# Stacking copies on a second queue, late weights moved, last tails on VectorE, expert norm ahead, in a four-layer attention kernel

**Profiler page.** One profiled execution on the slowest core, in us unless ns is written; L12 is line 12 of the kernel. 1 busy time (PEld: TensorE's weight loads), 2 busy tenths in 40 slices (PEclk: granted clock), 3 DMA queues, 4 the chain that ended last, 5 costly groups with the idle time before them and its releaser, 6 DMA issues.

```text
span 5218.0 us, 122447 instructions
## 1 busy us (share of the span) xinstructions
PE 4649.3 (89%) x47748; PEld 2159.8 (41%) x47748; DVE 4096.4 (79%) x8574; ACT 3573.0 (68%) x4867; POOL 1649.4 (32%) x2335
## 2 busy tenths in 40 slices
PE   4799999999999688877999999999999999999997
PEld 2244444444443467762333333333333433333333
DVE  4698888888887344437888888888898888888884
ACT  2377777777777344433777777777787777777776
POOL 4334444444341100023323233332313232323321
PEclk9799999999999799997999999999999999999998
DMA  2211211211211111111212212121221212112110
GB/s 66 66 54 50 69 53 49 69 54 47 64 38 43 54 57 56 53 48 54 64 50 68 56 54 65 53 70 48 61 66 48 68 43 60 55 44 63 39 53 7
DMA packets 347979, 284.41 MB, mean 55 GB/s; under 512 B 52775, under 2 KB 303866, under 8 KB 347404
## 3 DMA queue, kind: packets, MB, share of 16 engines
q1 hardware_dynamic: 345096, 276.05, 18.6%
q10 hardware_dynamic: 2308, 0.54, 0.1%
HBM read 86.98 MB, written 26.11 MB: 22 GB/s over the span
## 4 chain that ended last, share of the span: by engine, by line
PE 37%; DVE 7%; ACT 5%; issue 4%; SPq 1%; POOL 0%; DMA 0%; ACTq 0%; POOLq 0%; DVEq 0%
PE pb_obank L1122 14%; PE pb_dbank L1135 8%; PE pb_aunit L1098 6%; DVE pb_c_maxs L797 6%; ACT pb_probs L879 5%; PE pb_aunit L1182 2%; PE pb_aunit L1172 1%; PE pb_dbank L1189 1%; PE pb_aunit L1215 1%; PE pb_aunit L1209 1%; PE pb_aunit L1199 1%; PE pb_aunit L1161 1%; PE pb_aunit L1106 1%; DVE pb_c_mbf L807 0%; PE pb_aunit L1143 0%
## 5 line engine op out<-in xcount | busy, mean ns | idle before, releaser
L797 DVE TENSOR_REDUCE pb_c_maxs<-pb_dbank 128x1 f32<-128x512 f32 (+1 forms) x3584 | 2046.8, 627 | 336.9 <-PE pb_dbank L1135 318.1
L879 ACT ACTIVATE pb_probs<-pb_aunit 128x1024 f32<-128x1024 f32 (+1 forms) x1792 | 1760.6, 1024 | 309.8 <-PE pb_aunit L1098 250.8
L797 DVE TENSOR_REDUCE pa_c_maxs<-pa_dbank 128x1 f32<-128x512 f32 (+1 forms) x1792 | 1028.5, 627 | 180.1 <-PE pa_dbank L1135 166.2
L879 ACT ACTIVATE pa_probs<-pa_aunit 128x1024 f32<-128x1024 f32 (+1 forms) x960 | 937.3, 1023 | 192.8 <-PE pa_aunit L1098 158.8
L1122 PE MATMUL pb_obank<-pb_probs,kept_vaug 128*9 128x256 f32 x13312 | 946.3, 381 | 4.9 <-ACT pb_probs L879 2.4
L1135 PE MATMUL pb_dbank<-kept_kst,kept_qst 62*128 62x512 bf16 (+1 forms) x4096 | 770.3, 341 | 114.0 <-DVE pb_c_maxs L797 92.4
L1098 PE MATMUL pb_aunit<-kept_qst,kept_kst 64*128 64x256 bf16 x6144 | 578.3, 272 | 70.0 <-ACT pb_probs L879 48.1
L1135 PEld LDWEIGHTS pb_dbank<-kept_kst,kept_qst 62*128 62x128 bf16 x4096 | 229.1, 93 | 665.8 <-DVE pb_c_maxs L797 483.3
L1122 PE MATMUL pa_obank<-pa_probs,kept_vaug 128*9 128x256 f32 x6656 | 467.1, 381 | 1.3 <-ACT pa_probs L879 0.8
L1135 PE MATMUL pa_dbank<-kept_kst,kept_qst 62*128 62x512 bf16 (+1 forms) x2048 | 403.1, 346 | 46.9 <-DVE pa_c_maxs L797 21.9
L1122 PEld LDWEIGHTS pb_obank<-pb_probs,kept_vaug 128*9 128x9 f32 x13312 | 243.8, 89 | 372.1 <-issue 202.8
(11 more groups left out here) (505 smaller groups left out, 6257.3 us busy)
## 6 DMA issues: line engine op xcount, KB each, us to landing
kept_kst<-kept_keys SPq DMA_DIRECT2D x576, 200.1 KB
kept_cin<-in_ctx SPq DMA_DIRECT2D x37, 768.0 KB
context_turned<-moe_ct SPq DMA_DIRECT2D x16, 800.5 KB
kept_qst<-pb_c_qsp SPq DMA_DIRECT2D x384, 32.0 KB
kept_turned<-context_turned SPq DMA_DIRECT2D x16, 400.5 KB
kept_turned<-context_turned SPq DMA_DIRECT2D x16, 400.0 KB
pa_z_qst<-pa_z_qsp SPq DMA_DIRECT2D x192, 32.0 KB
pa_z_kst<-pa_z_ksp SPq DMA_DIRECT2D x192, 32.0 KB
```

Of the source, the lines that this page charges most:

```text
L797: dve.tensor_reduce(dst, dbank[N % RING_D][:, 0:cnt * width].rearrange("p (s c) -> p s c", s=cnt), AX.X, ALU.max).then_inc(d_free, 1)
L879: act.activation(probs[u % RING_P][0:rows].rearrange("p a i q -> p (a i q)"), src[0:rows, :], ACT.Exp, scale=HD ** -0.5).then_inc(a_free, 1)
```

**Old kernel.**

| what | us |
|---|---|
| median of 3 runs | 5217.85 (5217.83 to 5220.52) |
| the profiled execution, its time | 5219.81 |
| its span in the profile | 5218.0 |
| busy, TensorE / VectorE / ScalarE / GpSimd | 4649.3 / 4096.4 / 3573.0 / 1649.4 |
| TensorE busy in the stretch 120 to 160 / 160 to 200 | 20.85 / 27.22 of 40 |
| TensorE busy in 400 to 600 | 187.68 of 200 |
| TensorE busy in 1700 to 1760 | 28.77 of 60 |
| TensorE busy in 2300 to 2400 | 55.02 of 100 |
| TensorE busy in 5180 to 5218 | 13.61 of 38 |
| `pb`, weights of the later layers, issued by SyncE's queue | 2337.40 to 2346.19 |
| `pb`, split of the first keys done on GpSimd (L1018) | 2349.50 |
| `pb`, first keys' copies (`kst`, L720) issued | 2354.21 to 2366.92 |
| `pa`, first keys split on GpSimd (L1018) | 41.41 |

**Reference program.**

```python
def block(x, ctx, mod):            # layers 0 and 3, 16 heads of width 8
    sh, sc, gate_a, sh2, sc2, gate_m = mod
    h = ln(x) * (1 + sc) + sh
    x = x + gate_a * (attend(h @ Wq + bq, h @ Wk + bk, h @ Wv + bv) @ Wo + bo)
    c = ln(ctx) or ctx             # 1601 keys
    x = x + attend(ln(x) @ Wqc + bqc, c @ Wkc + bkc, c @ Wvc + bvc) @ Woc + boc
    h = gelu((ln(x) * (1 + sc2) + sh2) @ W1 + b1)
    return x + gate_m * (h @ W2 + b2)

def experts(x, bank, anchor):      # layer 1
    nx = ln(x) * gamma + beta
    ev = softmax((nx @ Wq) @ (bank @ Wk).T * s) @ (bank @ Wv)
    ...                            # router, three experts, gate
    return x + g * (routed @ out_w + out_b)

x = block(x, ...); x = experts(x, ...); x = x + cross(x, ...); x = block(x, ...)
```

**Modification.**

1. ScalarE's queue issues the 12 query copies of the first batches (`pa`: `c` 0 and `z` 0 to 3; `pb`: `c` 0 and 1); SyncE's queue keeps the key copies. ScalarE issues them at the place of `kq` in its own sequence, after waiting for the split.
2. The transfers of the later layers' weights are issued after the first `kq` instead of before it. What VectorE and TensorE do with them moves from ahead of the first `M` to a new step `w` ahead of the first second-half `Rt`. The buffers they pass through are now those of the MLP (`z`, `hg`) instead of those of the exponentials.
3. In `pb` the steps ahead of the first `kq` are sorted: context, norm, keys, then transposes and queries.
4. In the last batch of a `c` stream the steps after `proj`, `h` and `fc2` run on VectorE instead of GpSimd.
5. The first expert norm runs inside `pa`, after the last `ln2`, and VectorE's `bias_parts` of the expert phase moves from batch 0 to batch 2.

```diff
+OPENING = {"ldx": 0, "ldc": 0, "lda": 0, "cs": 0, "ca": 0, "ctx": 1, "ln": 2, "k": 3, "xt": 4, "q": 5}
...
+    first_kq = next(j for j, (tok, _, _) in enumerate(PROG) if tok[0] == "kq")
+    if len(first) > 1:
+        PROG[:first_kq] = sorted(PROG[:first_kq], key=lambda e: OPENING.get(e[0][0], 6))
+    first_rt = next(j for j, (tok, _, _) in enumerate(PROG) if tok == ("Rt", 1))
+    PROG.insert(first_rt, (("w",), PROG[first_rt][1], 0))
...
             for j, (tok, s, i) in enumerate(PROG):          # SyncE
-                if j == first_kq:
+                if j == first_kq + 1:
                     constants()
...
-                    sp.wait_ge(s.q_sp, i + 1)
-                    for t in range(6):
-                        for par in range(2):
-                            lo = par * ROWS
-                            sp.dma_start(s.qst[w][lo + t:lo + K_ROWS:6, :, :], s.qsp[lo:lo + ROWS, Q_PART[t], :]).then_inc(s.q_st, 16)
+                    if (s.key, i) not in by_act:
+                        ...
                     sp.wait_ge(s.k_sp, i + 1)
...
+                elif k == "kq" and (s.key, i) in by_act:     # ScalarE
+                    wait(act, s.filled, s.fills)
+                    if i >= 2:
+                        act.wait_ge(a_full, last_score(s, i - 2))
+                    act.wait_ge(s.q_sp, i + 1)
+                    for t in range(6):
+                        for par in range(2):
+                            lo = par * ROWS
+                            act.dma_start(s.qst[i % 2][lo + t:lo + K_ROWS:6, :, :], s.qsp[lo:lo + ROWS, Q_PART[t], :]).then_inc(s.q_st, 16)
...
+                if k == "w":                                 # VectorE
                     weights()
+                    N = nd[tok, s.key, i]
+                    dve.wait_ge(d_full, N + 1)
+                    for j, o in enumerate(late):
+                        dve.tensor_copy(o.w.bq[:], dbank[N % RING_D][:, 2 * j:2 * j + 1])
+                        ins = dve.tensor_copy(o.w.bk[:], dbank[N % RING_D][:, 2 * j + 1:2 * j + 2])
+                    ins.then_inc(d_free, 1)
...
+                elif k == "w":                               # TensorE
+                    N = nd[tok, s.key, i]
+                    wait(pe, d_free, N - RING_D + 1)
+                    pe.wait_ge(apart, 1)
+                    for j, o in enumerate(late):
+                        pe.matmul(dbank[N % RING_D][:, 2 * j:2 * j + 1], o.w.browp[:, 0, :], one[:], start=True, stop=True)
+                        ins = pe.matmul(dbank[N % RING_D][:, 2 * j + 1:2 * j + 2], o.w.browp[:, 1, :], one[:], start=True, stop=True)
+                    ins.then_inc(d_full, 1)
...
+    def last_of(s, i):
+        return s.has_ctx and i == len(s.items) - 1
...
+                elif k == "proj" and last_of(s, i):          # VectorE; GpSimd: "... and not last_of(s, i)"
+                    residual(dve, tok, s, i, spec, spec.w)
+                elif k == "h" and last_of(s, i):
+                    gelu_cube(dve, tok, s, i, spec, spec.w)
+                elif k == "fc2" and last_of(s, i):
+                    mlp_residual(dve, tok, s, i, spec, spec.w)
...
+        def gelu_cube(eng, tok, s, i, spec, w):              # the three former GpSimd steps; the other two likewise
+            ...
+            eng.tensor_tensor(s.hg, s.z, s.z, ALU.mult).then_inc(s.g_p, 1)
+            eng.wait_ge(s.g_p, 3 * j + 1)
+            eng.tensor_scalar(s.hg, s.hg, 4 * GELU_CUBE, 1.0, ALU.mult, ALU.add).then_inc(s.g_p, 1)
+            eng.wait_ge(s.g_p, 3 * j + 2)
+            eng.tensor_tensor(s.hg, s.hg, s.z, ALU.mult).then_inc(s.g_p, 1)
...
+                if tail is not None and k == "ln2" and s.has_ctx and i == len(s.items) - 1:
+                    dve.wait_ge(kept.moe_x, 16)
+                    expert_stats(dve, kept, kept.moe_xin, kept.moe_ln[0], 0)    # VectorE
...
+                    expert_norm(pool, kept, kept.moe_xin, mhalf[:, 0:QT], 0)    # GpSimd
...
-                if k == "ln":                                # expert phase, VectorE
+                if k == "ln" and n:
...
-                    if n == 0:
+                    if n == 2:
                         bias_parts()
...
-                if k == "ln":                                # expert phase, GpSimd
+                if k == "ln" and n:
```

More of the change, by code:

```diff
@@ L165, in __init__ @@
         self.moe_acols, self.moe_rrow = part(N_COLS), part(EXPERTS)
+        self.moe_xn = part(QT * D).rearrange("p (t d) -> p t d", d=D)
+        self.moe_st, self.moe_ag = part(QT * 6).rearrange("p (t d) -> p t d", d=6), part(QT * 2).rearrange("p (t d) -> p t d", d=2)
+        self.moe_rs = [part(QT) for _ in range(3)]
+        self.moe_ln = [sem(f"moe_{n}") for n in ("ln_stats", "ln_small", "x_ln")]
         self.first_x, self.moe_in, self.moe_x, self.moe_c, self.moe_cols = (sem(n) for n in ("first_x", "moe_consts", "moe_x", "moe_c", "moe_cols"))
@@ L504, in merge_maxima, with attention_phase @@
     return out
-def attention_phase(nc, nm, kept, early, first, tail, streams, cols_d, rows_d, late_x, fill_late, places):
+OPENING = {"ldx": 0, "ldc": 0, "lda": 0, "cs": 0, "ca": 0, "ctx": 1, "ln": 2, "k": 3, "xt": 4, "q": 5}
+def attention_phase(nc, nm, kept, early, first, tail, by_act, streams, cols_d, rows_d, late_x, fill_late, places):
     PROG = merge_maxima(stage_list(streams, late_x, places))
+    first_kq = next(j for j, (tok, _, _) in enumerate(PROG) if tok[0] == "kq")
[3 more added lines that the diff above has]
+    PROG.insert(first_rt, (("w",), PROG[first_rt][1], 0))
     na, nd, ns, nv, no, out_before, values_before = {}, {}, {}, {}, {}, {}, {}
@@ L564, in attention_phase @@
         probs = [sb(f"probs{i}", [P, 2, 2, NQ]) for i in range(RING_P)]
-        raw, raw_row, row = (probs[i][:].rearrange("p a i (b d) -> p (a i b) d", d=D) for i in range(3))
+        raw, raw_row = (sb(f"{streams[0].key}_{n}", [P, MC, NQ])[:].rearrange("p c (b d) -> p (c b) d", d=D) for n in ("hg", "z"))
+        row = raw[:, 4:8, :]
         if early is not None:
@@ L612, in attention_phase @@
                 s.xn2, s.x2t = sb(f"{m}_xn2", [P, QT, D]), sb(f"{m}_x2t", [P, NQ])
-                s.z, s.hg = sb(f"{m}_z", [P, MC, NQ]), sb(f"{m}_hg", [P, MC, NQ])
+                s.z, s.hg = (t.rearrange("p (c b) d -> p c (b d)", b=2) for t in (raw_row, raw))
                 s.x2a, s.x2 = sb(f"{m}_x2a", [P, QT, D]), sb(f"{m}_x2", [P, QT, D])
@@ L644, in attention_phase, with residual, mlp_residual @@
         N_CONSTS = sum(8 + (4 if spec.mlp else 0) for spec in late)
+        def residual(eng, tok, s, i, spec, w):
+            eng.wait_ge(a_free, a_done(tok, s, i))
+            eng.wait_ge(s.x_res, s.res_to[i + 1] * 16)
+            eng.tensor_tensor(s.x1a[:], s.x1a[:], w.bo_rows[:].unsqueeze(1).to_broadcast([P, QT, D]), ALU.add).then_inc(s.d_lin, 1)
+            eng.wait_ge(s.d_lin, s.lin_to[i] + 1)
+            if spec.gate is not None:
+                eng.tensor_tensor(s.x1a[:], s.x1a[:], s.gate[:].unsqueeze(1).to_broadcast([P, QT, D]), ALU.mult).then_inc(s.d_lin, 1)
+                eng.wait_ge(s.d_lin, s.lin_to[i] + 2)
+            wait(eng, s.d_x2, s.mlp_to[i])
+            if i and not s.items[i - 1][0].mlp:
+                eng.wait_ge(s.x_out, 16 * i)
+            eng.tensor_tensor(s.x1[:], s.x1a[:], s.xres[:], ALU.add).then_inc(s.d_x1, 1)
+        def gelu_cube(eng, tok, s, i, spec, w):
+            j = s.mlp_to[i]
+            eng.wait_ge(a_free, a_done(tok, s, i))
+            if j:
+                eng.wait_ge(a_full, a_done(("fc2",), s, i - 1))
+            eng.tensor_tensor(s.hg, s.z, s.z, ALU.mult).then_inc(s.g_p, 1)
[3 more added lines that the diff above has]
+            eng.tensor_tensor(s.hg, s.hg, s.z, ALU.mult).then_inc(s.g_p, 1)
+        def mlp_residual(eng, tok, s, i, spec, w):
+            j = s.mlp_to[i]
+            eng.wait_ge(a_free, a_done(tok, s, i))
+            eng.tensor_tensor(s.x2a[:], s.x2a[:], w.b2_rows[:].unsqueeze(1).to_broadcast([P, QT, D]), ALU.add).then_inc(s.d_lin2, 1)
+            eng.wait_ge(s.d_lin2, 2 * j + 1)
+            eng.tensor_tensor(s.x2a[:], s.x2a[:], s.dgate[:].unsqueeze(1).to_broadcast([P, QT, D]), ALU.mult).then_inc(s.d_lin2, 1)
+            eng.wait_ge(s.d_lin2, 2 * j + 2)
+            wait(eng, s.x_out, 16 * i)
+            eng.tensor_tensor(s.x2[:], s.x2a[:], s.x1[:], ALU.add).then_inc(s.d_x2, 1)
         @block.sync
@@ L771, in weights @@
                     ins = set_apart(dve, w.browp[:, 1, :], w.brow[:, 1, :])
[L772 to L778, removed]
+                ins.then_inc(apart, 1)
             dve.memset(one[:], 1.0)
             dve.memset(obank[:], 0.0).then_inc(ones_set, 1)
-            for j, (tok, s, i) in enumerate(PROG):
-                if j == first_m:
+            for tok, s, i in PROG:
+                k, (spec, n) = tok[0], s.items[i]
+                if k == "w":
                     weights()
-                k, (spec, n) = tok[0], s.items[i]
-                if k == "M":
```

(54 more changed lines are left out.)

32 lines of the change are left out of this document (9 added, 23 removed).

**Effect.** The kernel now needs 0.53% less time.

The changed kernel takes 5189.88 us, the median of four runs (5187.15 to 5193.0), against 5217.84 us (5213.69 to 5220.52) for the kernel before in the same session: 28.0 us less, a ratio of 0.9947 with a 95% interval of 0.993 to 0.9965.

The account below looks back on a forecast made before the run. TensorE and VectorE were taken to bound the unchanged middles of the attention phases, so gains come at seams where TensorE stands still. Terms 23, 7, 8 and 5 sum to 43 us, taken as 40: 5178 us, 8 in 10 between 5163 and 5196.

Parts of the forecast that it names:

- 3 taken off beforehand: Whole kernel: the terms sum to 43 us but 40 was taken, since shifted starts will meet other waits.
- The opening of the first attention phase: Start of `pa`: query and key copies issued side by side on two queues, less the weight step; 23 us gained.
- The first batch: `pa`'s opening: keys no longer queue behind 8.00 us of query copies, so first maxima come about 8 us sooner.
- The next two: `pa`'s next two batches: only 3 and 4 us kept, as ScalarE stands in its queue while exponentials wait.
- The first cross batch and the self batch behind it: `pa`, where the first cross batch waits 20.62 us: its keys and the self batch behind ahead by some 10 us.
- The 2 us taken off for the weight step: `pa`'s opening: the moved weight step costs VectorE and TensorE about 2 us.
- The opening of the second attention phase: Start of `pb`: context first, so the key split ends sooner; 9 to 10 gained, 3 given back, sum 7 us.
- gain of 9 to 10: `pb`'s opening: keys, issued behind weights and 7.94 us of query copies, split about 5 us sooner; 9 to 10 us gained.
- The tails: Ends of both attention phases: VectorE's product takes 1.23 us against GpSimd's 2.34; about 4 us each, 8 together.
- The expert phase: Expert phase: the norm's wait goes and bias parts no longer delay the context's moves; 5 us gained.
- the wait for the norm: Expert phase: this wait of 3.67 us goes, within the term of 5 us.
- The way to the other side: All seven stackings: ScalarE holds its queue 8 us, exponentials late, 56 us lost against 43 gained, 5231 us; slower given 0.04.

**Why the forecast direction held, and where its sum failed.**

The kernel became 28.0 us faster (5217.84 to 5189.88), where 40 had been forecast (5178, range 5163 to 5196). The main cause is the second queue. With all query copies put back on SyncE's queue, and everything else of the change kept, the kernel took 5207.6 us: 17.7 of the 28.0 us were gone, by the traces 12.1 in the opening of the first attention phase and 4.5 in that of the second. Behind it come the tails (back on GpSimd, the kernel took 5198.2, 8.3 more, in one run) and the expert phase's bias parts (back at batch 0, 5194.45, 4.6 more, in one run). The moved weight step (in which VectorE and TensorE prepare the weights of the later layers) works against them: put back at the opening it makes the kernel faster still, 5183.0. These differences overlap and needn't add up to 28.0. That the total fell into the range owes something to luck: the two openings brought 19 to 21 us less than their terms, and about 5 us more from the other terms and 3 taken off beforehand made up for part of it.

**The opening of the first attention phase: 23 us forecast, 14.2 measured behind the first cross batch, 12.5 at the phase's end.** The mechanism was right, the size wrong. The first batch was forecast at 8 and brought 7.2, since its copies take 8.6 us side by side instead of 8.0 alone. The next two were forecast at 7 together and brought 4.1 (from 7.2 to 11.3). The first cross batch and the self batch behind it were forecast at 10 and brought 2.9 (from 11.3 us ahead to 14.2). That is the term that failed. It took the 20.62 us that TensorE waited before as if half of them went. But beside the cross batch's key copies ScalarE needs 15.27 us for the 12 query copies, and does nothing else meanwhile: its next activation, the values, comes after 15.72 us, and TensorE waits 10.65 us for it. With the cross batches' query copies back on SyncE's queue the phase was 12.3 us ahead once its lead had settled, against 14.3 (13.8 to 14.8 in three runs with the same code there), so the second queue is still worth about 2 us at this place. The 2 us taken off for the weight step were not to be seen here: the kernel with that step cut down to VectorE's own copies was 14.4 us ahead there, against 14.2, and with the whole step back at the opening it was 12.7 ahead. Where the 1.7 us between 14.2 and 12.5 go in the rest of the phase was not tried.

**The opening of the second attention phase: 7 us gained in the forecast (the upper end of 9 to 10 less 3), 3.3 lost in the trace.** This is the step that failed outright, in two places. First, the gain of 9 to 10 was read from the keys alone. Their copies are indeed issued 9.0 us sooner after the phase's start (27.86 us before, 18.85 after). But then the queries are last: they are issued 20.68 us after the start, where it was 19.88 before, and take 14.85 instead of 7.94. The last copy is issued at 35.5 us instead of 40.6, and the first scores come 5.05 us sooner, just as much. The Trainium skill, page "DMA: Bandwidth & Descriptors", section "Issuing engines are not separate DMA queues", says that transfers started by several engines run on the same 16 DMA engines and interleave there, and that several engines save only the time of initiating them, usually small beside the transfer. This trace agrees in that the two sets slow each other down: from the first copy to the last it takes 20.69 us one behind the other and 16.68 side by side, which saves 4.0 and not the 7.94 of the shorter set. How much the saving is worth, the measurement decides here: 17.7 of the 28.0 us hang on the second queue.

Secondly, the weight step was priced at 3 us and stops VectorE's reductions for 5.3 longer. Before, it filled a stretch in which TensorE waited for copies anyway. In its new place, ahead of the second half of the first batch's maxima stack, VectorE's reductions and TensorE's scores are both at work, and the chain goes from VectorE to TensorE and back: from one reduction to the next VectorE has 5.50 us there. With the step put back at the opening it has 0.19, the second attention phase reached its third maxima in 167.58 us instead of 173.13, and its first scores came no later. With TensorE's turn alone left out VectorE has 2.17 us there and the phase took 169.67, so 3.3 of the 5.3 are the turn and 2.0 VectorE's own copies of the weights. The interval behind the stop, from the second maxima to the third, is also 1.3 to 2.0 us longer in all five kernels that have the turn there (40.0 to 40.7, against 38.6 to 38.7 in the three that haven't). On top of both comes ScalarE's standing for the second batch's copies (10.63 us "issue" ahead of an exponential), for which the sum had nothing in this phase: it makes VectorE's next reduction 1.3 to 2.5 us later than in two kernels without that standing. With 5.3, 1.3 and 1.3 these account for 7.9 of the 8.3 us by which the changed kernel takes longer from the first scores to the third maxima.

**The tails: 8 us forecast, 9.0 measured.** The first tail is 4.6 us shorter (34.1 to 29.5), the last 4.4 (31.4 to 27.0). With the steps back on GpSimd they took 33.7 and 30.8. This step held, with its reason: on this chain of one product after another the faster engine's time counts.

**The expert phase: 5 us forecast, 5.9 measured at its first scores and 8.8 by the phase's end.** The size held by luck, the reason didn't. Of the 5, most (3.67) was the wait for the norm. It did go, but the next wait took it up. With the norm ahead and the bias parts back at batch 0, TensorE's first products started as early as with the whole change, and then its scores waited 6.71 us for VectorE's moves of the context instead of 3.42; the scores came 0.3 us sooner than before. Moving the bias parts out of VectorE's way made the other 5.6. The 2.9 us between the scores and the phase's end can't be claimed: executions of kernels that have the same expert code gained between 8.8 and 12.1 us over this phase.

**The way to the other side: ScalarE held for 8 us in each of seven stackings, 5231 us.** The mechanism is there and the hold is longer than feared, up to 15.72 us in one stacking. But it came at seams at which TensorE had waited for the copies before, 20.62 us at the first cross batch and 16.31 at the second phase's opening, so it took away part of the gain instead of reversing it: with all copies on one queue and no hold at all the kernel is 17.7 us slower.

So of the 43 us in the sum, 9 to 10.5 are missing in `pa`'s opening and 10 in `pb`'s; tails and expert phase gave 1 and 4 more. What is left is 27 us, and the two spans differ by 26.8.

**What to carry to other kernels.**

Issuing from a second queue saves the part that the two sets of transfers don't slow down in each other, and it holds the engine that issues; so count it as the later of the two ends, both with the longer times, and ask what that engine owes to others meanwhile. A step that fills a wait costs next to nothing; moved behind the wait into a stretch where two engines feed each other, it costs its whole chain, so before moving preparation out of an opening look whether the opening was waiting for something else. And a wait that disappears is worth only as much as the distance to the next one on the same path: read both before adding it to the sum.

**What the runs showed of the hardware.**

In the openings of the kernel before, twelve query copies of 32 KB each were issued in 7.9 to 8.3 us on SyncE's queue alone. On ScalarE's queue it took 8.6 us beside the first self batch's key copies of 32 KB, and 12.5 to 15.7 (over all runs) beside the 200 KB key copies of a phase's first cross batch on SyncE's queue. The key copies also slow down at the second phase's opening, from 12.71 to 14.26 us (12.64 in the run with the weights back at the opening). What the transfers moved meanwhile can be read from busy times by stretch (columns: stretch, length, busy of PE, PEld, DVE, ACT and POOL, granted clock of TensorE, DMA share, GB/s). In the kernel before, at `pb`'s opening, the queries alone and then the keys alone:

```profile
2346.30:2354.00 7.70, 1.56 (x8) 1.59 (x9) 2.84 (x17) 0.56 (x1) 6.94 (x11) 0.50 0.22 53
2354.30:2366.50 12.20, 2.99 (x15) 2.25 (x13) 0.35 (x4) 1.60 (x4) 8.55 (x17) 0.64 0.47 139
```

and in the changed kernel, both together:

```profile
2321.00:2333.50 12.50, 0.66 (x2) 0.29 (x2) 0.00 (x0) 0.00 (x0) 10.79 (x22) 0.50 0.51 150
```

Side by side they move 150 GB/s, where the keys alone moved 139: the second queue adds little to the rate here, and the DMA engines are busy for only 0.51 of the time in the mean. So the two queues share something; what it is wasn't tried, and the mean doesn't show whether some of the 16 engines were full.

This stop of TensorE costs more than its length. Three stretches of the changed kernel around the weight step, in the same columns:

```profile
2400.00:2430.00 30.00, 25.43 (x306) 10.24 (x302) 27.04 (x61) 22.14 (x27) 5.67 (x13) 1.00 0.09 31
2432.50:2437.00 4.50, 4.50 (x39) 1.43 (x42) 1.84 (x7) 2.31 (x3) 0.00 (x0) 0.55 0.11 31
2437.50:2474.00 36.50, 33.38 (x375) 13.29 (x371) 33.18 (x59) 27.88 (x32) 8.88 (x8) 1.00 0.10 28
```

and the two groups of 16 value products that stand in the second and third stretch, in the timeline of the same kernel, with the weight step ahead of them:

```profile
2430.71 0.55 PE L1221 MATMUL pb_dbank<-pb_one,pb_c_hg 1*128 1x1 f32 x2 [2.99 <-DVE pb_c_hg L177]
...
2434.40 1.90 PE L1154 MATMUL pb_obank<-pb_probs,kept_vaug 128*9 128x256 f32 x16
...
2437.86 1.05 PE L1154 MATMUL pb_obank<-pb_probs,kept_vaug 128*9 128x256 f32 x16
```

After a wait of 2.99 us and products of one column the granted clock is 0.55, near the lower of its two levels (1.2 of 2.4 GHz), for the next 4.5 us, and the same 16 products take 1.90 instead of 1.05 us. In the kernel that left out those products of one column TensorE waited only 2.59 us at this place, the clock stayed at 1.00 in the 4.5 us behind (2428.0 to 2432.5), and the same 16 products took 1.05 us. So the wait of 2.59 us by itself didn't bring the clock down; the longer one together with the products did. The scores that end the stop of VectorE's reductions run in the slow stretch, and it fits that the interval to the next maxima is 1.3 to 2.0 us longer in every kernel with the turn; that the clock is all of it isn't shown.
